# Aggregating normalised rows before the weights, with the adjacency gathered by GpSimd

**Profile.** One profiled execution on the slowest core, in us unless ns is written; L12 is line 12 of the kernel. 1 busy time (PEld: TensorE's weight loads), 2 busy tenths in 40 slices (PEclk: granted clock), 3 DMA queues, 4 the chain that ended last, 5 costly groups with the idle time before them and its releaser, 6 DMA issues.

```text
span 611.0 us, 14419 instructions
## 1 busy us (share of the span) xinstructions
PE 473.2 (77%) x4216; PEld 386.9 (63%) x4217; DVE 429.9 (70%) x1209; ACT 244.4 (40%) x365; POOL 257.9 (42%) x290
## 2 busy tenths in 40 slices
PE   3489989776988949949869699475989999999700
PEld 2334558665866838838758588364778889778600
DVE  2579894656679668678776787765667677789826
ACT  1379962223324332242332331314555556555411
POOL 2245430212212346225143352465756666566633
PEclk9879999888988988969969899695999999999955
DMA  9990089999999979999989999075567445865387
GB/s 221 230 179 0 1 149 224 237 250 248 264 270 289 293 228 259 254 239 270 286 189 263 255 247 248 35 235 185 171 207 219 149 138 169 297 209 156 94 278 230
DMA packets 93031, 127.76 MB, mean 209 GB/s; under 512 B 9143, under 2 KB 75836, under 8 KB 91840
## 3 DMA queue, kind: packets, MB, share of 16 engines
q1 hardware_dynamic: 80112, 99.23, 67.3%
q0 software_dynamic: 9936, 24.77, 12.3%
q10 hardware_dynamic: 2944, 3.29, 2.2%
HBM read 98.29 MB, written 32.63 MB: 214 GB/s over the span
## 4 chain that ended last, share of the span: by engine, by line
PE 24%; issue 23%; DMA 22%; DVE 15%; POOL 4%; ACT 4%; SPq 4%; DVEq 1%; ACTq 1%; POOLq 0%
DMA stage<-in_adj_dram 17%; PE bank L1141 8%; PE bank L1156 7%; SPq L365 3%; PE bank L1128 3%; PE bank L1048 2%; DVE x_sb L990 2%; DMA stage<-dispatched 2%; DVE mask L766 2%; DMA bg_bc<-in_L_ffn_bg_dram 2%; POOL dispatched L468 2%; ACT mask L581 1%; PE bank L1060 1%; PE bank L1061 1%; POOL rs L495 1%
## 5 line engine op out<-in xcount | busy, mean ns | idle before, releaser
L1060 PE MATMUL bank<-z_flat,maskT 128*128 128x257 f16 x1024 | 245.7, 286 | 45.9 <-DVE tsum L796 26.5
L1061 PE MATMUL bank<-z_lo,maskT 128*128 128x256 f16 x1024 | 245.0, 285 | 0.0
L1060 PEld LDWEIGHTS bank<-z_flat,maskT 128*128 128x128 fp8e4 x1024 | 105.0, 103 | 64.0 <-issue 47.1
L581 ACT ACTIVATE mask<-stage,m 128x2048 fp8e4<-128x2048 int32 x32 | 64.1, 2002 | 180.8 <-DMA stage<-in_adj_dram 180.8
L515 POOL DMA_INDIRECT pair_out<-rows,enum x92 | 95.9, 1042 | 53.1 <-issue 52.1
L1061 PEld LDWEIGHTS bank<-z_lo,maskT 128*128 128x128 fp8e4 x1024 | 104.6, 102 | 15.7
L468 POOL DMA_INDIRECT dispatched<-rows,slot x64 | 73.9, 1155 | 23.7 <-issue 17.3
L495 POOL TENSOR_TENSOR rs<-ve,mhalf 128x1 f32<-128x1 f32 x32 | 20.4, 637 | 146.2 <-DVE ve L816 94.9
L624 ACT ACTIVATE stage<-bank,b1c,sc 128x256 f32<-128x256 f32 x92 | 51.9, 565 | 64.6 <-PE bank L1141 40.9
L1141 PE MATMUL bank<-stage,w 128*128 128x256 f16 x552 | 70.8, 279 | 4.3 <-DVE stage L950 4.0
L1156 PE MATMUL bank<-w,stage 128*128 x552 | 68.0, 273 | 1.3 <-DVE stage L964 1.3
(11 more groups left out here) (149 smaller groups left out, 596.5 us busy)
## 6 DMA issues: line engine op xcount, KB each, us to landing
stage<-in_adj_dram SPq DMA_DIRECT2D x128, 512.0 KB, 12.5
stage<-dispatched SPq DMA_DIRECT2D x46, 258.0 KB
dispatched<-pad SPq DMA_DIRECT2D x16, 258.0 KB
x_sb<-in_x_dram SPq DMA_DIRECT2D x32, 128.0 KB, 7.7
wst<-in_L_ffn_W_dram POOLq DMA_DIRECT2D x16, 256.0 KB, 8.5
z_lo<-pair_out SPq DMA_DIRECT2D x4, 1024.0 KB, 5.3
maskT<-pair_out SPq DMA_DIRECT2D x4, 1024.0 KB, 8.2
dispatched<-pad POOLq DMA_DIRECT2D x14, 258.0 KB, 8.6
```

What stands on the lines that cost most here:

```text
L581: sc.activation(mask_v[u % 2][1], stage_v[s], ACT.Sigmoid, bias=m100[:, 0:1], scale=200.0, saturate=False).then_inc(s_mA, 1)
L1060: mm(acc[u % 2][:, 0:D + 1], a, z_hi[:, i, :], start=(i == 0), stop=False)
L1061: last = mm(acc[u % 2][:, 0:D], a, z_lo[:, i, :], start=False, stop=(i == NT - 1))
```

**Starting point.**

| what | us |
|---|---|
| median of 3 runs | 613.29 (611.72 to 620.35) |
| the profiled execution | 612.81, span 611.0 |
| PE / VectorE / ScalarE / GpSimd busy | 473.2 / 429.9 / 244.4 / 257.9 |
| first mask matmul with z_lo starts (setup is before it) | 87.8 |
| last mask matmul starts | 406.4 |
| setup product with the folded weights, PE busy | 48.8 |
| spacing of mask matmuls in an unbroken run | 0.11 |
| GpSimd's idle between two indirect DMAs that follow each other ("issue") | 0.30 |

**Reference program.**

```python
xn  = layernorm(x)                               # 4096 x 256
mask = (adj > 0)
agg = mask @ xn / max(mask.sum(1), 1)
self_f = xn @ W_self + b_self
nb_f   = agg @ W_nb + b_nb
x = x + relu(concat([self_f, nb_f]) @ W_comb + b_comb)

xn = layernorm(x)
logits = xn @ Wg + bg                            # 8 experts, the best 2 are kept
h = gelu(xn @ W1[e] + b1[e])
y = h @ W2[e] + b2[e]
x = x + softmax(top2) weighted sum of the two y
```

**Patch.**

- The neighbour sum is taken over the normalised rows themselves (`z_hi`, `z_lo` now hold normalised x in two parts). The product of all tiles with the folded weights leaves the setup. Each main step instead transposes the summed tile and the tile's own rows (eight 128 x 128 blocks) and applies the folded weights to both: two products of six matmuls with 256 columns, in the place of six with 512 columns in setup.
- ScalarE and VectorE make the two parts of the sum, ScalarE copies the transposed blocks; x is loaded by the queues of SyncE and ScalarE, half each.
- The adjacency goes from SyncE's plain DMAs (runs of 1 KB) to GpSimd's indirect DMAs (128 partitions, runs of 4 KB), four for each step, in GpSimd's one instruction stream. The order of the columns in the mask and its transpose follows.
- The lags of the later steps grow by one; some small buffers shrink or move.

```diff
-    adj_v = adj.rearrange("(q k c e) (a n) -> k e q a c n", q=G, k=NG, c=Q, e=B, a=16)
+    adj_q = adj.rearrange("n (g j) -> (n g) j", g=G)
...
-        X1, NORM, LOGIT, SCORE, HOT, SLOT = 3, 4, 5, 7, 10, 12
-        PT, PL, PR = 3, 4, 9
+        AGG, X1, NORM, LOGIT, SCORE, HOT, SLOT = 3, 4, 5, 6, 7, 10, 12
+        PT, PL, PR = 4, 4, 9
...
 def _(sp):
-            def load_adj(t, u, known):
-                for h in range(2):
-                    s = 2 * (u % 2) + h
-                    if known is None or known >= 2:
-                        sp.wait_ge((s_mD, s_mA)[h], t - 1)
-                    for i in range(2):
...
-                        sp.dma_start(stage[:, s, i, :], src).then_inc(s_adj[s], 16)
-
-            steps(sp, load_adj, 1, NT)
+            for i in range(len(XCUT) - 1):
+                load_x(sp, i, (0, 1))
...
 def _(pool):
+            def gather(t, h):
+                s = 2 * (t % 2) + h
+                if t >= 2:
+                    pool.wait_ge((s_mD, s_mA)[h], t - 1)
+                for b in (2 * h, 2 * h + 1):
+                    gp.indirect_dma_start(
+                        out=stage[:, s, b % 2, :], out_offset=None, in_=adj_q[:, :],
+                        in_offset=bass.IndirectOffsetOnAxis(ap=gidx[:, 0:1], axis=0),
+                        element_offset=(b * NQ + t // B * P + t % B) * N).then_inc(s_adj[s], 16)
...
+            gather(0, 1)
+            gather(0, 0)
+            for t in range(LO_DVE):
+                if t % B == 0 and t // B + 2 < NG:
+                    rstd(t // B + 2)
+                lo(t)
+                if t in (8, 12):
+                    gather(1, t // 4 - 2)
...
             for s in range(GATE_STEPS + 1):
                 if 0 <= s - X1 < NT:
                     t = s - X1
                     pool.wait_ge(s_ve2, t + 1)
...
+                for h in range(2):
+                    if s + 2 < NT:
+                        gather(s + 2, h)
                 for _ in range(1 if s < NT - 2 else 2):
                     if sent < B * ((s - SLOT) // B + 1):
                         dispatch(sent)
...
 def _(act):
+                if live(known, AGG):
+                    j, r = t - AGG, (u - AGG) % 4
+                    act.wait_ge(s_dg, 2 * j + 2)
+                    sc.activation(row16[:, at(j), 0:D].rearrange("p o d -> p (o d)"), acc[r % 2][:, 0:D], ACT.Copy, scale=rdeg[:, r:r + 1]).then_inc(s_agh, 1)
...
+                    sc.copy(aT[:, :], etp16[0]).then_inc(s_aev, 1)
...
 def _(pe):
-            def setup_step(t, u, known):
...
-            steps(pe, setup_step, 2, NT + 3)
...
             def main_step(t, u, known):
                 if live(known, 0):
...
+                    neighbours(u, 0, known == 0)
+                if live(known, 1):
+                    j, r = t - 1, (u - 1) % 2
+                    pe.wait_ge(s_agl, j + 1)
...
+                    for q in range(2 * KT):
+                        nc.tensor.transpose(etp16[0][:, q * P:q * P + P], row16[:, at(j), q * P:q * P + P].rearrange("p o d -> p (o d)"), ident[:, :])
+                    for q in range(2 * KT):
+                        z = (z_hi, z_lo)[q // KT][:, at(j), q % KT * P:q % KT * P + P].rearrange("p o d -> p (o d)")
+                        last = nc.tensor.transpose(etp16[0][:, (2 * KT + q) * P:(2 * KT + q) * P + P], z, ident[:, :])
+                    last.then_inc(s_atp, 1)
...
                 if live(known, 0):
+                    neighbours(u, 1, known == 0).then_inc(s_mm, 1)
+                if live(known, 1):
...
+                    product(zb, lambda q: aT[:, (2 * KT + q) * P:(2 * KT + q) * P + P], lambda wp, kt: wf[:, wp, kt, 0:D], True, False)
+                    product(zb, lambda q: aT[:, q * P:q * P + P], lambda wp, kt: wf[:, wp, kt, D:2 * D],
+                            False, True).then_inc(s_zp, 1)
```

More of the change, by code:

```diff
@@ L79, in gnn_moe_kernel @@
         row16 = rows[:, :].rearrange("p (t d) -> p t d", t=NT)
-        self_sb = rows[:, :].bitcast(F32).rearrange("p (t d) -> p t d", t=NT)
+        rows_f = rows[:, :].bitcast(F32).rearrange("p (t d) -> p t d", t=NT)
         row32 = rows[:, :].bitcast(I32).rearrange("p (t d) -> p t d", t=NT)
@@ L130, in gnn_moe_kernel @@
         m12 = sb("m12", [P, NT, 2], F32)
-        wdif = sb("wdif", [P, NT], F32)
-        wexp = sb("wexp", [P, NT], F32)
-        wden = sb("wden", [P, NT], F32)
+        wdif, wexp, wden = (xT[:, :].bitcast(F32)[:, i * NT:i * NT + NT] for i in range(3))
         wts = sb("wts", [P, 2, NT], F32)
@@ L207, in gnn_moe_kernel @@
         Y = len(yin)
-        tp16 = [b_[:, 0:2 * P].bitcast(F16) for b_ in tps]
         etp16 = [b_[:, :].bitcast(F16) for b_ in tps]
[L213 to L218, removed]
+        mask32 = [mask[:, i].rearrange("p b j -> p (b j)").bitcast(U32).rearrange("p (b k w) -> p b k w", b=G, k=NG) for i in range(2)]
+        maskT32 = [maskT[:, i].bitcast(U32).rearrange("p (k b w) -> p b k w", b=G, k=NG) for i in range(4)]
         maskT8 = [maskT[:, i].rearrange("p (k m e) -> p k m e", k=NG, e=B) for i in range(4)]
@@ L230, in gnn_moe_kernel @@
         s_st, s_ve, s_rs, s_nb = sem("stats_chain"), sem("variance"), sem("rstd"), sem("norm_scales")
-        s_xh, s_hi, s_lo, s_tp, s_xT = sem("normalised"), sem("hi"), sem("lo"), sem("transposed"), sem("transposed_copied")
-        s_zp, s_zhi, s_zlo = sem("setup_product"), sem("z_hi_made"), sem("z_lo_made")
+        s_xh, s_hiA, s_hiD, s_loD, s_loP = (sem(n) for n in (
+            "normalised", "hi_by_scalar", "hi_by_vector", "lo_by_vector", "lo_by_pool"))
+        s_agh, s_agl, s_atp, s_aev, s_zp = (sem(n) for n in (
+            "agg_hi", "agg_lo", "agg_and_self_transposed", "agg_and_self_copied", "combined_product"))
         s_adj = [sem(f"adj_loaded{i}") for i in range(4)]
@@ L321, in write_pad, with z_row, hi_made, lo_made @@
             row = eng.value_load(padrow[0:1, h, e:e + 1], min_val=0, max_val=2 * PART - TT)
-            eng.dma_start(xs_dram[bass.ds(row, TT), :].rearrange("(p s) n -> p (s n)", s=2),
-                          pad[:, :, :].rearrange("p s n -> p (s n)")).then_inc(s_padw[h], 16)
+            eng.dma_start(xs_dram[bass.ds(row, TT), :].rearrange("(p s) n -> p s n", s=2),
+                          pad[:, :, :].to_broadcast((P, 2, RW))).then_inc(s_padw[h], 16)
+        HI_DVE, LO_DVE = 24, 28
+        def z_row(t):
+            return z_hi[:, at(t), 0:D].rearrange("p o d -> p (o d)")
+        def hi_made(eng, t):
+            if t < HI_DVE:
+                eng.wait_ge(s_hiA, t + 1)
+            else:
+                eng.wait_ge(s_hiD, t - HI_DVE + 1)
+        def lo_made(eng, t):
+            if t < LO_DVE:
+                eng.wait_ge(s_loP, t + 1)
+            else:
+                eng.wait_ge(s_loD, t - LO_DVE + 1)
         def load_experts(eng, held, lags, t, u, known):
@@ L335, in load_experts, with load_x @@
             held["tiles"] = {j: r for j, r in kept.items() if j > u - max(lags)}
+        XCUT = (0, 1, 2, 4, NG)
+        def load_x(eng, i, quadrants):
+            a, b = XCUT[i:i + 2]
+            for g in quadrants:
+                eng.dma_start(x_sb[Q * g:Q * g + Q, B * a:B * b, :].rearrange("p (k e) d -> p k (e d)", e=B),
+                              x_v[g, a:b].rearrange("k c n -> c k n")).then_inc(s_x[i], 16)
         def apart(eng):
@@ L443, in _ @@
             pool.wait_ge(s_pad, 1)
-            gp.iota(pad32[:, :, D:D + 1], [[1, 2], [0, 1]], base=2 * N, channel_multiplier=2).then_inc(s_pad, 1)
+            gp.iota(pad32[:, D:D + 1], [[0, 1]], base=2 * N, channel_multiplier=1).then_inc(s_pad, 1)
+            pool.wait_ge(s_pad, 2)
+            for g in range(G):
+                if g:
+                    pool.wait_ge(s_gi, g)
+                gp.iota(gidx[Q * g:Q * g + Q, :], [[0, 1]], base=g, channel_multiplier=4 * B).then_inc(s_gi, 1)
+            for w, b_ in enumerate((b_self, b_nb)):
+                pool.dma_start(bcol[:, w, :], b_.rearrange("(t p) -> p t", p=P), allow_slow_non_contiguous=True).then_inc(s_small, 16)
+            pool.wait_ge(s_gi, G)
             def rstd(k):
                 pool.wait_ge(s_ve, k + 1)
-                gp.tensor_tensor(rs[:, 0, at(B * k, B)], ve[:, 0, at(B * k, B)], mhalf[:, :], ALU.pow).then_inc(s_rs, 1)
-            rstd(0)
+                gp.tensor_tensor(rs[:, at(B * k, B)], ve[:, at(B * k, B)], mhalf[:, :], ALU.pow).then_inc(s_rs, 1)
+                pool.wait_ge(s_rs, k + 1)
+                gp.tensor_tensor(nbx[:, at(B * k, B)], mean[:, at(B * k, B)], rs[:, at(B * k, B)], ALU.mult).then_inc(s_nb, 1)
+            def gather(t, h):
[7 more added lines that the diff above has]
+                        element_offset=(b * NQ + t // B * P + t % B) * N).then_inc(s_adj[s], 16)
             def expert_load(k):
@@ L469, in dispatch, with lo @@
                         out=xs_dram[:, :], out_offset=bass.IndirectOffsetOnAxis(ap=slot[:, t, c:c + 1], axis=0),
```

(175 more changed lines are left out.)

200 lines of the change are left out of this document (61 added, 139 removed).

**After the run.** New time over old: 1.0951, so slower.

| | median us | against the kernel before (95% interval) |
|---|---|---|
| before, 10 runs | 614.98 (609.55 to 624.22) | |
| after, 10 runs | 671.07 (669.47 to 676.47) | 1.0951 (1.0905 to 1.0997), slower |

The account below looks back on a forecast made before the run. The prediction took GpSimd to bound the 20 main steps that dispatch, at 10.6 us, and TensorE the other 12, at 9.6. Its terms gave 613 - 32 + 8 + 5 = 594 us, range 570 to 622.

Parts of the forecast that it names:

- The term for the main stage: Main stage, 32 steps: 327 us in place of 318.6, so 8 us more than before.
- Setup, 32 us less: Setup: about 1.0 us a tile on ScalarE, so the first mask matmul starts near 55 instead of 87.8 us.
- Runs of 4 KB take the wait for adjacency away: Main stage: 4 KB runs should remove most of the 85.5 us that ScalarE's masks wait for adjacency in 16 steps.
- TensorE's step rises to about 9.2 us: Main stage: 12 matmuls and 8 transposes more add about 1.8 us to TensorE's step, making it 9.2 or so.
- GpSimd needs 10.6 us a step, so the main stage is 327 us: Main stage: gathers 6.2, dispatches 3.1, rstd 0.6, small work 0.7 us in 20 dispatching steps; with 12 others, 327 us.
- the prediction's own 6.2 us for four gathers: GpSimd, each main step: four indirect DMAs at 1.27 us, with 0.28 between two, take 6.2 us.
- In the 12 steps without dispatch TensorE would set 9.6 us: Main stage, 12 steps without dispatch: TensorE's 9.2 us with some stalls, say 9.6 us a step.
- Longer lags, 5 us: Before the experts begin: longer lags add about 5 us.
- The strongest way to the other side, 638 us at 11.6 us a step: Main stage: gathers queue behind dispatches and rstd, tiles land late, 11.6 us a step, 638 us; chance of slower 0.15.

**Why the prediction was wrong.**

The prediction said 594 us, from 613 by three terms: 32 us less in setup, 8 more in the main stage, 5 more before the experts. The result is 671.07 us, 9.5% slower than before. The term for the main stage failed: it was 86.4 us more.

Main cause of the outcome: the change moved the adjacency's loads into GpSimd's single instruction stream, which has two pauses in every four steps, and that stream became the bound. Once in four steps GpSimd makes a reduction over partitions (a maximum for the scale of expert weights). It stands idle before the reduction and again before the next rstd, its one-element-a-row arithmetic on the variance, with nothing in the trace to wait for. A period of four steps in the kernel after takes 52.6 us, and GpSimd accounts for all of it but 1.1: 22.6 us for sixteen gathers, 12.9 in the two pauses, the rest dispatches, rstd and small work. With the reduction replaced by a plain addition, which leaves out the maximum over partitions, both pauses were gone and the kernel took 606.31 us; with the reduction kept and SyncE loading the adjacency (quarters of 32 partitions) it took 631.07; with both edits 592.35. So it takes both edits to win the whole 79 us.

- *Setup, 32 us less.* Right: the first mask matmul starts at 52.1 in place of 87.8 us, 35.7 us less, by the way that was given: ScalarE's tile fell from 1.44 to 0.80 us. What loading x by two queues added was not tried.
- *Runs of 4 KB take the wait for adjacency away.* Right in effect: ScalarE's masks wait 4.8 us in 13 steps, where it was 85.5 in 16. No run kept runs of 1 KB with the rest of the change, so it stays open how much the length of the runs did.
- *TensorE's step rises to about 9.2 us.* Right as its own limit: with SyncE's loads, two undisturbed steps start their combined products 9.16 us apart (267.39 and 276.55 us). With the reductions out as well, the main stage is 379.5 - 54.3 = 325.2 us, 10.2 a step, the wait of TensorE for VectorE is 8.6 us in 16 steps, and the kernel is faster than before. So the added products and transposes by themselves are not what made the kernel slower.
- *GpSimd needs 10.6 us a step, so the main stage is 327 us.* This step failed: its sum held busy times and short gaps between DMAs and put the pauses at nothing. The part that it held was near, and on the high side: 31.5 + 7.1 = 38.6 us in four steps is 9.7 a step. One of the two pauses stood in a row that the prediction used: before the rstd GpSimd was idle for 65.7 us in 16 steps, of which 29.1 "issue" and not VectorE. The other, in the 28.7 us before four reductions in the same stretch (21.5 of them "issue"), stood in the trace but in none of its rows. The prediction gives no reason for leaving this idle time out. It is not room: with sixteen gathers added to four steps the pauses stayed (14.6 us before, 12.9 after), and nothing ran in them. In one period of four steps of before (256.8 to 296.5 us) 14.6 of 39.7 us are such pauses and 8.2 us are real slack, time spent waiting for VectorE. Filling the slack gives 39.7 - 8.2 + 22.6 = 54.1 us with the measured cost of the gathers, near the measured 52.6; with the prediction's own 6.2 us for four gathers, so from before alone, it would have been 56.3. With 12.9 us of pauses in four steps, 9.7 becomes 12.9 a step. The main stage took 405.0 us, 86.4 more than before and not 8.
- *In the 12 steps without dispatch TensorE would set 9.6 us.* Wrong too: before the first dispatch one period, from reduction to reduction, took 151.35 - 102.31 = 49.0 us, about 12.3 a step. There GpSimd has less work, but it waits for VectorE for only 4.0 us of the 49.0: the two pauses, 8.2 and 6.9 us, fill its stream there too.
- *Longer lags, 5 us.* Right in size: the time from the last mask matmul to the end grew by 6.2 us. No run tried the lags alone.
- *The strongest way to the other side, 638 us at 11.6 us a step.* It named the place, gathers and rstd in one stream, and asked too little, since it had no pauses either: the step was 405.0 / 32 = 12.7 us.

Why the pauses cost more than before even without the gathers: in the old kernel, taking the reductions out gained some 11 us that can't be told from nothing (ratio 0.9819, 0.9605 to 1.0033); in the new one with SyncE's loads it gained 39. The trace of the latter shows the path: a late rstd, VectorE waiting for it first in its step, the remainder of the sum behind that in VectorE's order, and TensorE's transposes waiting for the remainder, up to 7.9 us at a time. By the code, TensorE now takes each sum back from VectorE in the middle of the next step, so that there is about half a step of slack. That VectorE's order is to blame was read from the waits and not tried: no run put the rstd's user behind the sum.

**What to carry to other kernels.**

Before you give an engine more work, take one whole period of its stream apart into work, gaps that belong to its own instructions, and waits for a named engine; only the last is room. On GpSimd, count a reduction over partitions between other arithmetic as the 13 to 15 us of the stream that it took here, not as its 0.4 us, and keep it out of a stream that feeds anything on the path. When an experiment moves a load to another queue, see first that the new shape keeps as many DMA engines busy.

**What the runs showed of the hardware.**

- A reduction over partitions on GpSimd is shown as 0.39 us with 5.9 to 6.9 us of nothing before it in the main stage of after (7.3 in one period of before), and the next rstd, a GpSimd elementwise operation, has 7.0 to 8.2 us of nothing before it there, with five to seven DMAs between the two, and 7.1 to 7.7 in before, with one to three. A reduction that followed another one, with only DMAs between, had no pause (at 61.35 us in after). Both pauses vanish when an elementwise addition takes the reduction's place: the groups that had 5.9 and 7.0 us of "issue" then have 0.0 and none. The Trainium skill tells in GPSIMD Engine Reference, "Instruction dispatch", of about 6 us for the first call of a freshly loaded GpSimd kernel, with no instruction for it in the profile. The pause of 5.9 us agrees in size, the one before the rstd is longer; that code is loaded in them is not shown by these traces.
- One DMA of 128 rows of 4 KB, written as 4 x 32, moved 104 GB/s at 2 tenths of the DMA engines, and the kernel took 955.19 us; the same bytes as four DMAs of 32 rows gave 631.07 us.
- A gather of 128 rows of 4 KB holds GpSimd for 1.12 us and 0.30 us follow before the next, about as much as a dispatch of the same number of rows of 1 KB (1.00 us and 0.30): with four times the bytes it took GpSimd about a tenth longer.
